# A gated state-space scan ahead of a mixture of experts: where the gate tiles are turned

## What was changed

For rows 1 and 2, counted from 0, the four gate tiles are no longer turned in the turned banks one at a time at steps 7 to 10, but in the work banks, two at step 9 and two at step 11, between the second and the third state tile. ScalarE copies them out in pairs at steps 12 and 13. The convolution of the row after next and the sums of the last row wait for those copies, since they use the same banks. Of the four products delta times u of a next row, two stay at step 15 and two move behind the next row's first drive. In the last stage the chain of every next row runs by one table, in place of one for the first row and another for the later ones.

```diff
@@ scan_block
+        def z_in_work(b):
+
+            return 0 < b < B - 1
+
@@ order of the turned banks
-                if 0 <= n - Z_AFTER < LT:
+                if not z_in_work(b) and 0 <= n - Z_AFTER < LT:
                     turns.append(("z", b, 0, n - Z_AFTER))
@@ GpSimd
                     for j in range(UNITS):
                         drive_of(b, n, j)
+                        if b and n == 0 and j == 0:
+                            du_of(b, (2, 3))
...
                         if n == NS - 1:
-                            du_of(b + 1, range(ET))
+                            du_of(b + 1, (0, 1))
@@ ScalarE
             def z_of(b, i):
-                g = place["z", b, 0, i]
-                act.wait_ge(turned_done, g + 1)
+                if z_in_work(b):
+                    act.wait_ge(z_turned, LT * (b - 1) + i + 1)
+                    src = work[i % 2]
+                else:
+                    g = place["z", b, 0, i]
+                    act.wait_ge(turned_done, g + 1)
+                    src = turned[g % 2]
                 if b and i == 0:
                     act.wait_ge(x1_done, LT * b)
-                nc.scalar.activation(sz[:, i, :], turned[g % 2][:], ACT.Copy).then_inc(z_done, 1)
+                nc.scalar.activation(sz[:, i, :], src[:], ACT.Copy).then_inc(z_done, 1)
...
+                    if z_in_work(b) and n in (12, 13):
+                        z_of(b, 2 * n - 24)
+                        z_of(b, 2 * n - 23)
                     decay_of(b, n, 1)
...
-                    if 0 <= n - Z_AFTER - 2 < LT:
+                    if not z_in_work(b) and 0 <= n - Z_AFTER - 2 < LT:
                         z_of(b, n - Z_AFTER - 2)
@@ TensorE, conv_of
                         pe.wait_ge(relu_done, ET * (b - 1) + e + 3)
+                        if z_in_work(b - 2):
+                            pe.wait_ge(z_done, LT * (b - 2) + e + 3)
@@ TensorE, sum_of
                     pe.wait_ge(relu_done, ET * B)
+                    pe.wait_ge(z_done, LT * (B - 1))
@@ TensorE
+            def turn_z_in_work(b, j):
+                pe.wait_ge(xn_done, LT * (b + 1))
+                if j < 2:
+                    pe.wait_ge(relu_done, ET * (b + 1) + 3 + j)
+                else:
+                    pe.wait_ge(z_done, LT * b + j - 1)
+                for i in range(LT):
+                    mm = nc.tensor.transpose(work[j % 2][:, i * P:(i + 1) * P], xn[:, i, j * P:(j + 1) * P], ident[:])
+                mm.then_inc(z_turned, 1)
...
+                    if z_in_work(b) and n in (9, 11):
+                        turn_z_in_work(b, n - 9)
+                        turn_z_in_work(b, n - 8)
...
-                    if 0 <= n - Z_AFTER < LT:
+                    if not z_in_work(b) and 0 <= n - Z_AFTER < LT:
                         turn_z(b, n - Z_AFTER)
@@ ffn_block; the three engines' loops take at = AT for every row
-    FIRST_AT = dict(experts=2, norm2=3, qk=3, energy=4, exp=6, xq=6, probT=8, product=10, norm3=11, xT=13)
-    LATER_AT = dict(experts=1, norm2=2, qk=2, energy=3, exp=5, xq=6, probT=8, product=10, norm3=11, xT=13)
+    AT = dict(experts=2, norm2=3, qk=3, energy=4, exp=6, xq=6, probT=8, product=10, norm3=11, xT=13)
```

More of the change, by code:

```diff
@@ L148, in scan_block @@
         summed = sem("summed")
+        z_turned = sem("z_turned")
         z_done = sem("z_done")
@@ L2047, in _ @@
             for b in range(B):
-                at = LATER_AT if b else FIRST_AT
+                at = AT
                 for t in range(FT):
@@ L2350, in _ @@
             for b in range(B):
-                at_tile = LATER_AT if b else FIRST_AT
+                at_tile = AT
                 if b:
```

## The program it belongs to

```python
# stage 1: hidden = ctx (4, 512, 256), z = layernorm(x) (4, 512, 512)
x_ = einsum('ed,bld->bel', in_proj_w, hidden)
u = silu(causal_conv4(x_) + conv_b)
dt_lo, Bm, Cm = split(einsum('ke,bel->bkl', x_proj_w, u))
delta = softplus(einsum('er,brl->bel', dt_proj_w, dt_lo) + dt_proj_b)
A = -exp(A_log)                                          # (DI, NS)
state = state * exp(d_t[..., None] * A) + (d_t * u_t)[..., None] * B_t[:, None, :]   # over 512 steps
y_t = einsum('ben,bn->be', state, C_t)
y = (y + D * u) * silu(z)                                # z is read as (b, e, l)
x = x + tanh(g_xattn[0]) * swapaxes(y, 1, 2)
...
# stages 3 and 4, for each row: attention over ctx, then
x = x + tanh(g_xattn[1]) * attention(layernorm(x), ctx)
h = fwht(silu(layernorm(x) @ W1.T) * (layernorm(x) @ W3.T))
x = x + tanh(g_ffn[1]) * (h @ W2.T)
```

## Where the time went without the edit

| what | value |
| --- | --- |
| time, median of 3 runs | 1422.43 us (1421.82 to 1427.24) |
| time of the profiled execution | 1424.23 us |
| span of the profiled execution | 1422.4 us |
| TensorE busy | 1245.1 us, 88% of the span |
| VectorE busy | 934.5 us, 66% |
| ScalarE busy | 640.1 us, 45% |
| GpSimd busy | 588.6 us, 41% |
| recurrence on VectorE, 128 times | 291.1 us, 2278 ns each |
| drive on GpSimd, 128 times | 304.3 us, 2407 ns each |
| turning on TensorE, 1024 transposes | 185.3 us |
| mean granted clock of TensorE | 0.925 |

### Its profile

How to read it: one execution, slowest core, us unless ns; L and a number is a source line. 1 busy time by engine, 2 the same in 40 slices (tenths; PEclk the granted TensorE clock), 3 DMA queues, 4 the chain that set the end, 5 groups by cost and what they waited for, 6 DMA issues and landing times. The chain is left out here.

```text
span 1422.4 us, 18369 instructions
## 1 busy us (share of the span) xinstructions
PE 1245.1 (88%) x6433; PEld 672.6 (47%) x6433; DVE 934.5 (66%) x1236; ACT 640.1 (45%) x1067; POOL 588.6 (41%) x394
## 2 busy tenths in 40 slices
PE   6887787788567768998999599999999999999998
PEld 3444444444454444446767244444444444444443
DVE  6897998999899877786675566545543454343222
ACT  5768876876888764443444333421131113100000
POOL 0866996998799827328782230002000110000000
PEclk8895896898659979999999799999999999999999
DMA  6010112003031015377654452112200030000000
GB/s 243 17 37 38 60 45 90 37 23 120 1 148 38 0 46 164 112 241 238 207 182 139 153 182 84 59 45 66 83 1 0 9 125 0 1 1 30 1 1 30
DMA packets 42992, 110.26 MB, mean 78 GB/s; under 512 B 6260, under 2 KB 7284, under 8 KB 41624
## 3 DMA queue, kind: packets, MB, share of 16 engines
q1 hardware_dynamic: 34920, 82.09, 16.3%
q0 software_dynamic: 7984, 27.01, 6.8%
HBM read 80.89 MB, written 28.18 MB: 77 GB/s over the span
## 5 line engine op out<-in xcount | busy, mean ns | idle before, releaser
L331 POOL TENSOR_TENSOR s_drive<-s_du,s_b_all 128x1024 f32<-128x1024 f32 x128 | 304.3, 2407 | 76.1 <-DVE s_state L683 40.4
L683 DVE TENSOR_TENSOR_SCAN s_state<-scan_decay,s_drive 128x1024 f32<-128x1024 f32 x128 | 291.1, 2278 | 18.1 <-POOL s_drive L331 7.0
L809 PE MATMUL scan_turned<-kept_ident,s_state 128*128 128x128 f32 x1024 | 185.3, 322 | 84.9 <-ACT s_sz L532 27.8
L809 PEld LDWEIGHTS scan_turned<-kept_ident,s_state 128*128 128x128 f32 x1024 | 138.0, 166 | 170.5 <-DVE s_state L683 88.2
L2178 DVE SCALAR_TENSOR_TENSOR f_hid<-ffn_u,f_sg 128x512 f32<-128x512 f32 x64 | 44.2, 690 | 224.9 <-PE ffn_u L2329 224.9
L2329 PE MATMUL ffn_g<-f_xt,f_wg 128*128 128x512 f16 x768 | 176.2, 379 | 5.6 <-DVE f_hid L2178 4.5
L2329 PE MATMUL ffn_u<-f_xt,f_wl 128*128 128x512 f16 x768 | 176.2, 379 | 0.0
L2338 PE MATMUL ffn_out<-f_wo,f_h 128*128 128x512 f16 x768 | 176.0, 379 | 0.0
L2035 ACT ACTIVATE f_sg<-ffn_g 128x512 f32<-128x512 f32 x64 | 38.2, 597 | 304.7 <-PE ffn_g L2329 304.7
L1965 POOL TENSOR_TENSOR f_rstd<-f_var_eps,f_half 128x4 f32<-128x4 f32 x7 | 7.2, 1029 | 358.5 <-DVE f_var_eps L2110 358.5
L2329 PEld LDWEIGHTS ffn_g<-f_xt,f_wg 128*128 128x128 f16 x768 | 74.7, 98 | 97.1 <-issue 7.1
(11 more groups left out here) (301 smaller groups left out, 1788.6 us busy)
## 6 DMA issues: line engine op xcount, KB each, us to landing
expert_out_scratch<-shared_rest SPq DMA_DIRECT2D x39, 256.0 KB
s_b_all<-b_rows_scratch SPq DMA_DIRECT2D x4, 2048.0 KB, 7.0
s_b_all<-b_rows_scratch SPq DMA_DIRECT2D x4, 1536.0 KB, 7.6
shared_raw<-w_down SPq DMA_DIRECT2D x10, 512.0 KB, 5.8
kept_early<-ctx_t SPq DMA_DIRECT2D x8, 512.0 KB, 4.4
shared_rest<-x SPq DMA_DIRECT2D x4, 1024.0 KB, 6.9
xn_scratch<-shared_xn SPq DMA_DIRECT2D x4, 1024.0 KB, 4.8
m_mix<-w_out POOLq DMA_DIRECT2D x8, 512.0 KB, 7.4
```

What stands on the lines that cost most here:

```text
L331: nc.gpsimd.tensor_tensor(drive[:, k % RING], du[b % 2][:, 2 * j:2 * j + 2, :], b_all[:, n, :].unsqueeze(1).broadcast_to([P, 2, L]), ALU.m ...
L683: nc.vector.tensor_tensor_scan(dst, by, add, 0.0, ALU.mult, ALU.add).then_inc(scan_done, 1)
L809: mm = nc.tensor.transpose(dst[:, e * P:(e + 1) * P], src(e), ident[:])
```

## Expected

The prediction took VectorE to set the scan's pace. Gains of 7.5 us (middle rows), 1.5 us (row changes) and 0.5 us (last stage) made 9.5 us, rounded down to 9: 1413.4 us, range 1408 to 1419.5.

## Measured

Change in run time: -0.69%.

The changed kernel took 1413.56 us (median of 5 runs, 1412.37 to 1416.39), the kernel before 1423.78 us over the 5 runs beside them. The ratio is 0.9931, 95% interval 0.9913 to 0.9950: some 9.8 us faster; the two medians differ by 10.2 us.

A forecast was written before the change was run, and what follows sets the result against it.

The forecast's parts named there:

- ScalarE's own work turns into waits for decays: Scan, third row: ScalarE busy from Relu through logarithm, so not the full 6.4 us of VectorE's waits is gained.
- 3.5 to 4 us for each middle row, and 0.5 us for each row change: Scan: gain from moved gate tiles in rows two and three, plus gain at three row changes from fewer early products.
- The split of the four products: Row changes: two products before the first drive, which comes 2.5 us earlier, the second drive no earlier; 0.5 us each.
- Moving parts of later chains touches little of the 4.5 us: Last stage: moving three parts by one tile hardly cuts TensorE's 4.5 us of hidden-product waits; 0.5 us gained.
- The way to a slower end that the prediction named: Scan: TensorE held before paired gate turns, 4.2 us at four places, 16.8 us, giving 1439 us; chance of slower 0.04.

## Looking back

### Why the prediction was right, and where its terms were off

The prediction was 1413.4 us and the kernel took 1413.56 us. That it came so close is luck. The scan's gain was put at 9 us and is 7.3 us in the two profiles; the last stage's was put at 0.5 us and is 3.65 us. The sum of 9.5 us, rounded down to 9, was also taken off 1422.43 us, while the kernel before took 1423.78 us in the comparison. In the scan the mechanism was right and its sizes were too large; in the last stage the gain was taken for next to nothing, and that was wrong.

**The main cause of the gain** is that VectorE, whose recurrences and additions set the pace of the scan, no longer stands behind the gate tiles in the two middle rows. Before, a gate tile sat in one of the two banks through which every state tile passes until ScalarE had copied it out. In the third row VectorE waited 1.39, 1.78 and 1.58 us for state tiles turned behind it, and 1.69 us for a decay that ScalarE gave late, after waiting 3.27 us for TensorE; 6.4 us in all. After, 1.23, 0.62 and 1.48 us are left. From its second recurrence to that of the next row, the second row took 119.73 us before and 116.00 us after, the third 119.70 and 116.75 us. With the gate tiles moved but all four products delta times u left ahead of the first drive, the two rows took 117.21 and 117.03 us, so in the traces 5.2 us are the gate tiles' own, the largest part; the last stage's 3.65 us come next. In time, the scan's part of the change alone took 1417.07 us beside 1422.82 us (ratio 0.9965, 0.9946 to 0.9984), the new table of the last stage alone 1419.62 us (0.9977, 0.9958 to 0.9997).

**"ScalarE's own work turns into waits for decays": right as a mechanism.** The prediction gave back part of the 6.4 us because ScalarE is busy without a pause from the Relu through exponent, subtraction and logarithm. The profile after names TensorE's turning for the three remaining waits, but each recurrence began 0.1 us after a decay had ended, and when the logarithm was replaced by a function that needs no table load, the second and the third wait vanished with TensorE's work unchanged.

**"3.5 to 4 us for each middle row, and 0.5 us for each row change": too much together.** The second row gave 3.73 us and the third 2.95 us with their row changes in them, where 4 to 4.5 us were forecast; the first row, with its row change alone, gave 0.87 us. The step that was mis-sized is what was taken off the waits: ScalarE's work alone. A row also ends with GpSimd: it starts when ScalarE's subtraction ends and works with hardly a pause, for 43 us, until the second drive of the next row, for which VectorE then waits. It was close to that before, where the first drive of the fourth row ended about 0.1 us ahead of its recurrence, so what a wait inside the row is worth when it goes is what lets GpSimd start sooner. Counted from the second recurrence of the third row, GpSimd started after 75.53 us in the kernel before and after 73.49 us in the changed one, 2.04 us sooner; the other 0.9 us of the row's gain go with the split products, as the next paragraph shows. With ScalarE alone relieved, by the function without table loads, GpSimd started no sooner, the third row stayed at 116.73 us, its waits turned into waits for drives, and the kernel took 1411.94 us. With half of the columns of GpSimd's sums and products left out as well, it took 114.02 us, and the kernel 1404.46 us.

**The split of the four products** was right in kind: it doesn't bring the second drive forward, and it keeps GpSimd from costing more. With all four products put back ahead of the first drive, waits for drives at the three row changes grew by 0.96, 0.86 and 0.87 us, against 0.5 us each in the prediction. The time, 1414.56 us, is not to be told from that of the whole change, so in time the split's worth is not shown.

**"Moving parts of later chains touches little of the 4.5 us" of waits for the hidden product: wrong.** It removed 3.3 us of the 4.5, and with the new table alone the last stage took 3.64 us less. The prediction had three waits and their sum, and did not ask in which tiles they lay. Two of them lay right behind the expert additions of the second and third row. At the first of the two VectorE, in order, stood 7.55 us in front of a load before it could turn to the product that TensorE needed. With only those additions moved back to the earlier tile, TensorE waited 5.58 and 4.39 us there and the kernel took 1430.71 us.

The way to a slower end that the prediction named, TensorE held in front of the paired gate turns, did not come about: in each middle row TensorE waited once, 0.62 or 0.63 us, for a gate copy, and the waits left before recurrences in the third row are for decays and drives.

### What to carry to other kernels

A tile that is read late should not share a short ring of buffers with tiles that pass at the pace of the bottleneck. When the wait is taken away, look for every engine that is busy without a pause up to the same point: here two were, and relieving one of them (ScalarE) alone shortened nothing in the row. And ask of a wait in which step it lies: an in-order engine that stands in front of a load holds up the urgent work queued behind it, so put work that waits for a transfer one step later.

### What the runs showed of the hardware that was not expected

In these runs two waits of TensorE cost half as much again as they lasted. With the expert additions moved back, TensorE was idle for 5.58 us, and the next twelve matmuls ran in 5.30 us in place of 2.75, at a granted clock of 0.62 over the 8 us window behind the wait; after an idle of 4.39 us they took 5.26 us. After the 2.30 us idle of the kernel before, they took 2.76 us at a granted clock of 1.00. So two waits of 10 us together made the last stage 15.5 us longer.
